# Turning the gathered z rows directly behind the r rows in a GRU step, and first steps without state products

### What is the reference?

```python
def step(h, xt):
    rec = h @ rec_kernel + b_r
    xz, xr, xh = jnp.split(xt, 3, axis=-1)
    rz, rr, rh = jnp.split(rec, 3, axis=-1)
    z = jax.nn.sigmoid(xz + rz)
    r = jax.nn.sigmoid(xr + rr)
    hh = jnp.tanh(xh + r * rh)
    h_new = z * h + (1.0 - z) * hh
    return (h_new, h_new)
...
x = emb_table[input_ids]
hs = _gru_scan(x, gru_kernel, gru_rec_kernel, gru_bias)
lengths = jnp.sum(input_mask, axis=1).astype(jnp.int32)
last = jnp.take_along_axis(hs, (lengths - 1)[:, None, None], axis=1)[:, 0]
logits = last @ emb_table.T
```

### What was edited?

In every block the four transposes (two in a half block) of the z rows stand directly behind those of the r rows and the wait for an earlier block's state, ahead of all state products. In the first step of lane 2 and of both halves of lane 3 the state products are left out, since the state is zero: the block signals r, c and z right behind its transposes, and DVE writes bias times r into `c_ps` in place of (c + bias) times r. That is three blocks of 250. The first steps of lanes 0 and 1 keep their products.

```diff
--- before.py
+++ after.py
@@ -40,6 +40,7 @@
     front: range = range(0)
     behind: range = range(0)
     early: bool = False
+    fresh: bool = False
 
 
 @dataclass
@@ -86,6 +87,7 @@
             user[s] = g
         blocks.append(Block(lane, c0, width, t, max(latest[h] for h in halves), slots, [filled[s] for s in slots], freed))
         blocks[g].split = g >= split_from and t > 0
+        blocks[g].fresh = g >= split_from and t == 0
         for h in halves:
             taken[h] += 1
             latest[h] = g
@@ -495,15 +497,19 @@
                 for slot, use in zip(b.slots, b.uses):
                     pe.wait_ge(s_gather[slot], 16 * 2 * use)
                 pe.wait_ge(s_z, g + 1)
-                add_rows(r_bank, b, 1, True)
-                if b.t == 0:
-                    pe.wait_ge(s_start, 2 if b.lane < 2 else 4)
+                turned = add_rows(r_bank, b, 1, True)
+                if b.fresh:
+                    turned.then_inc(s_rec, 2)
+                elif b.t == 0:
+                    pe.wait_ge(s_start, 2)
                 if g >= SETS:
                     pe.wait_ge(s_state, max(b.prev, g - SETS) + 1)
-                if not b.split:
+                turned = add_rows(z_bank, b, 0, True)
+                if b.fresh:
+                    turned.then_inc(s_z_in, 1)
+                elif not b.split:
                     add_state(r_bank, h, 1, False).then_inc(s_rec, 1)
                     add_state(c_bank, h, 2, True).then_inc(s_rec, 1)
-                    add_rows(z_bank, b, 0, True)
                     add_state(z_bank, h, 0, False).then_inc(s_z_in, 1)
                 else:
                     pe.wait_ge(s_state_hi, blocks[b.prev].parts)
@@ -720,8 +725,12 @@
                 z, r, new, kept_b, c_bank = (t[:, g % SETS, 0:b.width] for t in (z_ps, r_sb, cand, kept, c_ps))
                 dve.wait_ge(s_rec, 2 * g + 2)
                 dve.wait_ge(s_r, g + 1)
-                nc.vector.scalar_tensor_tensor(out=c_bank, in0=c_bank, scalar=bias_sb[:, 1, 2:3], in1=r,
-                                               op0=ALU.add, op1=ALU.mult).then_inc(s_scaled, 1)
+                if b.fresh:
+                    dve.wait_ge(s_start, 4)
+                    nc.vector.tensor_scalar(c_bank, r, bias_sb[:, 1, 2:3], None, ALU.mult).then_inc(s_scaled, 1)
+                else:
+                    nc.vector.scalar_tensor_tensor(out=c_bank, in0=c_bank, scalar=bias_sb[:, 1, 2:3], in1=r,
+                                                   op0=ALU.add, op1=ALU.mult).then_inc(s_scaled, 1)
                 if g > 0 and blocks[g - 1].parts:
                     state_parts(g - 1, blocks[g - 1])
                 dve.wait_ge(s_z, g + 1 + SETS)
```

### What does the profiler show before the change?

One profiled execution on the slowest core, in us unless ns is written; L12 is line 12 of the kernel. 1 busy time (PEld: TensorE's weight loads), 2 busy tenths in 40 slices (PEclk: granted clock), 3 DMA queues, 4 the chain that ended last, 5 costly groups with the idle time before them and its releaser, 6 DMA issues.

```text
span 1360.5 us, 17546 instructions
## 1 busy us (share of the span) xinstructions
PE 1134.8 (83%) x6031; PEld 821.3 (60%) x6031; DVE 795.5 (58%) x1481; ACT 679.8 (50%) x1203; POOL 764.7 (56%) x812
## 2 busy tenths in 40 slices
PE   7967788767877777777879889898889888999998
PEld 6944444434443444434467777777777767888875
DVE  6624545544544555445566666676667666777654
ACT  3523333333333333333356666666666657888744
POOL 0046666666666666666656666666666666666000
PEclk9978888898888898888989999999999999999999
DMA  8965554545554555555467877787787778999598
GB/s 255 392 241 141 147 152 144 154 138 155 147 152 141 151 151 144 146 142 154 139 193 244 255 246 250 248 256 247 244 255 250 247 251 260 303 298 305 214 367 332
DMA packets 127495, 294.29 MB, mean 216 GB/s; under 512 B 18096, under 2 KB 33456, under 8 KB 127408
## 3 DMA queue, kind: packets, MB, share of 16 engines
q0 software_dynamic: 51200, 157.34, 40.4%
q1 hardware_dynamic: 76208, 135.84, 28.2%
HBM read 171.30 MB, written 121.81 MB: 215 GB/s over the span
## 4 chain that ended last, share of the span: by engine, by line
PE 50%; another core or an unknown queue 15%; ACT 12%; issue 11%; DVE 10%; DMA 2%; POOL 0%; SPq 0%; DVEq 0%; ACTq 0%
PE r_ps L448 6%; PE x_ps L475 5%; PE c_ps L440 5%; DVE c_ps L723 4%; ACT logits L582 4%; PE x_ps L473 4%; PE x_ps L474 4%; PE c_ps L448 3%; ACT table_rows L590 3%; PE r_ps L440 3%; PE z_ps L448 3%; DVE c_ps L732 2%; ACT z_ps L592 2%; ACT table_rows L599 2%
## 5 line engine op out<-in xcount | busy, mean ns | idle before, releaser
L390 POOL DMA_INDIRECT gathered<-gate_table,index x800 | 762.8, 953 | 494.9 <-issue 204.6
L592 ACT ACTIVATE z_ps<-z_ps,zr_bias 128x512 f32<-128x512 f32 (+1 forms) x250 | 144.7, 579 | 266.2 <-remote 151.7
L440 PE MATMUL c_ps<-ident,gathered 128*128 128x128 f32 x800 | 119.0, 264 | 190.0 <-DVE c_ps L723 162.1
L440 PEld LDWEIGHTS c_ps<-ident,gathered 128*128 128x128 f32 x800 | 90.7, 144 | 287.4 <-DVE c_ps L723 222.9
L723 DVE SCALAR_TENSOR_TENSOR c_ps<-c_ps,bias_sb,table_rows 128x512 f32<-128x512 f32 (+1 forms) x250 | 162.4, 650 | 158.3 <-ACT table_rows L590 59.4
L582 ACT ACTIVATE logits<-x_ps,nan_row 128x512 f32<-128x512 f32 (+1 forms) x325 | 209.0, 678 | 57.1 <-PE x_ps L475 30.3
L732 DVE SCALAR_TENSOR_TENSOR c_ps<-z_ps,table_rows 128x512 f32<-128x512 f32 (+1 forms) x250 | 147.7, 591 | 152.2 <-ACT table_rows L599 110.1
L728 DVE TENSOR_TENSOR table_rows<-z_ps,state 128x512 f32<-128x512 f32 (+1 forms) x250 | 144.8, 579 | 153.2 <-ACT z_ps L592 91.7
L590 ACT ACTIVATE table_rows<-r_ps,zr_bias 128x512 f32<-128x512 f32 (+1 forms) x250 | 151.2, 605 | 164.1 <-remote 77.9
L599 ACT ACTIVATE table_rows<-c_ps,bias_sb 128x512 f32<-128x512 f32 (+1 forms) x250 | 150.5, 602 | 122.2 <-PE c_ps L440 69.5
L735 DVE TENSOR_TENSOR state<-table_rows,c_ps 128x512 f32<-128x512 f32 (+1 forms) x250 | 145.2, 581 | 26.1
(11 more groups left out here) (97 smaller groups left out, 1589.3 us busy)
## 6 DMA issues: line engine op xcount, KB each, us to landing
out_dram<-logits SPq DMA_DIRECT2D x192, 512.0 KB
gate_table<-table_rows SPq DMA_DIRECT2D x24, 768.0 KB, 5.2
gathered<-gate_table,index POOLq DMA_INDIRECT x800
emb_rows<-in_L_rec_emb_table_dram SPq DMA_DIRECT2D x48, 256.0 KB, 5.0
out_dram<-logits SPq DMA_DIRECT2D x8, 213.0 KB
logits<-in_r_input_ids_dram SPq DMA_DIRECT2D x1, 400.0 KB, 5.0
logits<-in_r_input_mask_dram SPq DMA_DIRECT2D x1, 400.0 KB, 5.7
gate_table<-table_rows SPq DMA_DIRECT2D x2, 192.0 KB, 9.4
```

Source lines behind the costliest of these rows:

```text
L390: nc.gpsimd.indirect_dma_start(tile_rows(slot, n).bitcast(F32), None, table, bass.IndirectOffsetOnAxis(ap=index[:, tile, b.t:b.t + 1], axi ...
L440: turned = nc.tensor.matmul(bank[:, n * P:(n + 1) * P].bitcast(F32R), tile_rows(slot, k)[:, gate * H:(gate + 1) * H], ident[:], is_transpo ...
L592: nc.scalar.activation(z_bank, z_bank, ACT.Sigmoid, bias=zr_bias[:, 0:1]).then_inc(s_z, 1)
```

### How long did it take before?

| what | value |
|---|---|
| time before, median of 3 runs | 1363.19 us (1360.12 to 1368.5) |
| the profiled execution's own time | 1362.34 us |
| its span in the profile | 1360.5 us |
| PE busy | 1134.8 us (83%) |
| DVE busy | 795.5 us (58%) |
| POOL busy | 764.7 us (56%) |
| ACT busy | 679.8 us (50%) |
| chain that ended last | PE 50%, another core or an unknown queue 15%, ACT 12%, issue 11%, DVE 10% |
| 200 to 300 us (lanes 0 and 1) | PE busy 78.77 us, granted clock 0.90 |
| 900 to 1000 us (lanes 2 and 3) | PE busy 89.16 us, granted clock 0.98 |

### Did it help?

Change in run time: +0.27%.

With the change the kernel takes 1367.88 us (median of 37 runs, 1363.46 to 1371.07) against 1364.13 us before (median of 37 runs, 1359.69 to 1368.5). The ratio is 1.0027 with a 95% interval of 1.002 to 1.0035: slower by 3.7 us. The profiled execution took 1365.73 us itself and spans 1363.9 us.

The account below looks back on a forecast made before the run. The prediction took PE to carry the path through the recurrence, waiting for the turn of the c rows. Its terms, 5 us lost less 7 us for mode changes and 3 us for first steps, gave -5 us: 1358 us, range 1346 to 1370.

Parts of the forecast that it names:

- nothing else does: Every block: r and c come 0.29 us later, z and a held-up scaling do not move; 0.02 us a block, 5 us lost.
- The gain from one change of mode fewer: Every block on PE: one change fewer between transposes and products saves an estimated 0.03 us a block, or 7 us.
- still holds by a hair: Lanes 0 and 1: PE's work covering DVE's scaling (0.77 us) falls from 1.22 to 0.93 us, still enough with 0.1 us hand-over.
- the prediction's slower rival: DVE scales late in most blocks, PE waits 0.25 x 100 + 0.12 x 150 = 43 us, less gains of 10: 1396 us; chance 0.11.
- The first steps: First steps of lane 2 and lane 3's halves: dropped products save 8.7 us, of which 3 us count as gained at the end.

### Why was the prediction wrong?

The prediction forecast 1358 us, 5 us faster; the kernel came out 3.7 us slower (ratio 1.0027 [1.002, 1.0035]), inside the range of 1346 to 1370 us and within 1%, but on the other side.

**The main cause.** It is the order, not the first steps: with the z rows moved and all products kept the kernel took 1.0026 times the time of before [1.0012, 1.0041]. And it is the order in one stretch, the mixed stretch, in which lane 2 (full-width blocks of 512 sequences) alternates with the two halves of lane 3 (half blocks): with the z rows moved only there it took 1.0034 [1.0018, 1.005], with them moved only in lanes 0 and 1 (and three first steps) 1.0003 [0.9988, 1.0018]. In the mixed stretch r is 0.345 us later in a full-width block and 0.17 us in a half block. With the z rows placed behind the r products there instead, so that r was on time and only c late, the ratio was 1.0001 [0.9986, 1.0016]. So the cost goes with the later r in the mixed stretch.

**The step that failed** is "nothing else does: z is ready at the same time, and where the scaling is held up by ACT or by DVE itself its time does not move", with its term of 0.02 us a block, 5 us in all. With the gain of 7 us set against it the order was to be 2 us faster; alone it was 3.5 us slower. The step took each block by itself. Each later r also moves what follows on ACT, and ACT works in order for two lanes. What the traces show in place of a small loss in every block is another rhythm of the whole mixed stretch. Under the old order one pair (full-width block and half block) takes 8.92 us (nine pairs, 80.3 us, from 906.7 to 987.0 us in the trace with the z rows moved in lanes 0 and 1 only). Under the new one (trace with them moved in all later blocks) three pairs take 27.0 to 27.1 us, 9.02 us a pair, with one wait of 1.6 us ahead of the c rows of a full-width block in each three. The c rows of such blocks in a row, first under the old order, then under the new one:

```profile
933.50 0.53 PE L440 MATMUL c_ps<-ident,gathered 128*128 128x128 f32 x4 [1.09 <-issue]
...
942.40 0.54 PE L440 MATMUL c_ps<-ident,gathered 128*128 128x128 f32 x4 [0.72 <-issue]
...
951.33 0.54 PE L440 MATMUL c_ps<-ident,gathered 128*128 128x128 f32 x4 [0.67 <-issue]
...
960.28 0.53 PE L440 MATMUL c_ps<-ident,gathered 128*128 128x128 f32 x4 [0.67 <-issue]
```

```profile
936.40 0.54 PE L440 MATMUL c_ps<-ident,gathered 128*128 128x128 f32 x4 [1.60 <-DVE c_ps L723]
...
945.53 0.54 PE L440 MATMUL c_ps<-ident,gathered 128*128 128x128 f32 x4
...
953.98 0.54 PE L440 MATMUL c_ps<-ident,gathered 128*128 128x128 f32 x4 [0.66 <-DVE c_ps L723]
...
963.43 0.54 PE L440 MATMUL c_ps<-ident,gathered 128*128 128x128 f32 x4 [1.64 <-DVE c_ps L723]
```

That is 26.8 us against 27.0 us. The long wait is the mark of the new rhythm and not its price: the next such block (945.53) has no wait at all. The price is 0.10 us a pair, 4.7 us if all 47 pairs ran so, of the 5.4 us that the stretch grew on average (427.8 against 422.4 us in seven traces). Waits of over 1.5 us are 10 to 16 where the order is new in the whole stretch and 1 to 6 where it is old. Ahead of 54 of the 55 in the four traces of the new order ACT had stood idle over 0.2 us in front of the copies of logits in the half block before (it had in 68 of the other 133 blocks too); it then did two copies (1.26 us), the tanh and the sigmoid of r, and DVE scaled only then. This idle time alone does not cost: with the z rows moved in the half blocks only, ACT had it in 26 places, but there were 7 long waits and the ratio was 0.9997 [0.9982, 1.0013]. That the later r makes this rhythm is shown by where the z rows were put; the steps between, by which 0.3 us turn into a wait of 1.6 us in every third pair, are read from the traces and were not tested.

**The granted clock** does a small part of it. In the trace after the change, the wait of 1.61 us that ends at 753.66 us, and what follows, in the windows view (PE busy first, granted clock third from the end):

```profile
751.70:755.20 3.50, 1.89 (x14) 1.36 (x13) 2.97 (x7) 2.33 (x5) 2.70 (x3) 1.00 0.83 260
755.20:758.60 3.40, 3.40 (x14) 3.11 (x14) 1.41 (x3) 1.73 (x5) 1.68 (x3) 0.51 0.84 242
758.60:762.00 3.40, 3.40 (x22) 2.83 (x22) 2.47 (x6) 2.28 (x4) 1.69 (x3) 0.99 0.75 240
```

PE is busy for 1.89 of 3.50 us, and then the clock is at its lower level, 1.2 GHz, for 3.4 us, with 14 matmuls where the next 3.4 us at 2.4 GHz hold 22. The mixed stretch has 3 to 6 such falls under the new order and 0 to 2 under the old one. The mean granted clock of a whole run was 0.9392 before (35 runs) and 0.9347 after (39 runs). But a fall is mostly paid out of the next wait: cycles of three pairs with a fall took 27.2 to 27.3 us, those without 27.0 to 27.1 us. At 0.2 us each, six falls are 1.2 us. Nor does the cost need a lower clock: with the z rows moved in the full-width blocks alone the ratio was 1.002 at a mean clock of 0.9392, against 0.9390 beside it, and with the first steps changed alone it was 0.9992 at 0.9378, against 0.9392. Where the clock falls in the runs without a kept trace is not known. The Trainium skill, TensorE: Matmul & The Clock Gate, section "Part 1: The HAM clock gate", has the same two levels, set by how busy PE has been lately; this trace agrees (0.51 after the stretch with 1.89 us of work).

**The gain from one change of mode fewer** (from transposes to products and back), put at 0.03 us a block and 7 us, was right in size as work: the z product ends 0.024 us earlier in lanes 0 and 1, 0.015 and 0.031 us in full-width and half blocks of the mixed stretch, 6 us in all. It becomes time only where PE is the bound: in the last 50 half blocks, which have two units (of three logits products each) in front of the c rows, the waits ahead of the c rows are at most 0.7 us in all once the first two blocks are past, and the stretch takes 153.9 us on average under the new order (three traces) and 155.7 us under the old (seven). In lanes 0 and 1 no gain could be measured.

**The cover of 0.93 us that "still holds by a hair"** in lanes 0 and 1, PE's work between the end of the c product and the c rows: no loss could be measured there, as forecast, but not for the reason given. The cover did not hold even before the change. In the 96 blocks 4 to 99 PE waited ahead of the c rows in 57, 131 us in all, and after the change in 58, again 131 us, though r and c are 0.34 us later and not 0.29. So the condition of the prediction's slower rival (DVE scales late in most blocks) was met, and its price (0.25 us in each of these blocks) was not paid. That the small number came out right here is luck. What sets these waits was not tested.

**The first steps**, put at 3 us gained of 8.7 us of products: alone they gave a ratio of 0.9992 [0.9978, 1.0007], about 1 us, with 3 us at the edge of the interval. The 8.7 us add recorded durations that overlap. From each start to the next, the three products of lane 2's first step (1.48, 1.91 and 1.35 us, 4.7 us in the prediction) hold PE for 1.27, 0.93 and 0.79 us, 3.0 us. The traces settle no more: from the end of the c rows of block 99 to that of block 105 it took 28.8 us with this half of the change alone and 31.5 us with the whole change, against 29.6 to 31.2 us in the eight traces that keep the products.

**What stays open.** With the z rows moved in the full-width blocks alone the ratio was 1.002 [1.0006, 1.0033], in the half blocks alone 0.9997 [0.9982, 1.0013]. That puts more of the cost on the full-width blocks, but the one trace of the kernel with the full-width blocks moved shows neither the longer stretch nor the waits, and single traces differ by as much as the effect. How much each part bears is not settled. That both together cost more than either alone (1.0034) would fit a rhythm that needs a late half block and a late full-width block, but the intervals do not show it.

### What carries over to other kernels?

An operand that is not wanted yet should not stand in front of one whose chain through other engines is waited for, even when the sum of the work is the same or a little less. A cover worked out for one block says little where several blocks share an engine that works in order: look for the rhythm over several blocks, and ask what a shift does to it. Regrouping to save changes of mode pays where the engine is packed (here the last 50 half blocks, 1.8 us of 155.7) and not where it waits.

### What did the runs show of the hardware?

PE's signals come late in a way that the records of its matmuls don't explain. Before the change the last z product of a half block ended at 980.82 us by the records, ACT had been idle since 980.87 us, and its sigmoid of z started at 983.28 us, 2.40 us later, by a signal that came then; all the while PE went on with 14 matmuls and got DVE's signals in time. In lanes 0 and 1 such times cover 172 us of the 554 us of blocks 4 to 99 (waits of ACT that go on over 0.35 us past the recorded end of what it waits for, 85 of them before the change), and 167 us after the change: by the records they are neither PE's work nor ACT's. The Trainium skill, Perfetto Trace Analysis, section "Tensor Engine Instruction (MATMUL, LD_WEIGHTS)", says that the end of a matmul in a profile is worked out and not observed. These traces agree that it cannot be relied on, but whether the product or only its signal was late, and why, no run here shows. What the change moved is which signals are hit (by over 0.2 us). In the 48 half blocks of the mixed stretch it was that of z in 25 to 40 under the old order and in 16 to 18 under the new one. Idle time of over 0.2 us ahead of the copied unit stood in 4 to 17 of them under the old order and in 28 to 31 under the new one.

One program's executions differ by more than this effect (1359.69 to 1368.5 us before), and so do their stretches, so one trace against one trace would have misled: the mixed stretch of the two first traces differs by 0.4 us (423.7 and 424.1 us), the averages of three and four traces by 5.4 us.
